# Putting the MLP and the second FFN of a hybrid attention / delta-rule layer off by one block

## The diff under test

In iteration t the MLP and the second FFN are now those of block t - 1 (s in the new code), and one more iteration follows at the end for the last block's. Their work is spread over the iteration: gate and up products between the tiles of the first FFN, MLP down ahead of the third transpose, FFN tiles in the convolution stage. The pair products of block t, its lanes, the substitution and all of its scan move beside the attention of block t + 1: pair matmuls at unit 4, scan from about unit 8 on, one chunk a unit. The first pass over scores moves from units 13 to 20 to two a unit in units 14 to 17, and that of the next block's fourth part from unit 24 on to unit 25 on. The transposed maxima are sent to the query stacks from ScalarE's DMA queue instead of SyncE's. x2 and z are kept in rings of three and two instead of being copied; the MLP's and second FFN's tiles use banks 4 and 7 instead of 6 and 7. The diff is cut to its core.

```diff
--- before
+++ after
@@ -39,19 +39,20 @@
 PADROW = SROWS + 3
 BIG = 1e30
 LOG_EXP_SET = "natural_log_exp_and_others"
+SILU_SET = "silu_and_others"
 LN_EPS, RMS_EPS, L2_MIN2 = 1e-5, 1e-6, 1e-24
 HALF = FT // 2
 SUB = 32
 SPAN = W + SUB
 VE = DK + 1
 RING = 3
-STEP = 3
-AHEAD = 3
-PASS1 = [(0, s) for s in range(13, 21)] + [(1, s) for s in range(24, 32)]
+BEGIN = 8
+PASS1 = {14: (0, 0, 1), 15: (0, 2, 3), 16: (0, 4, 5), 17: (0, 6, 7)}
+PASS1.update({25 + v: (1, v) for v in range(8)})
 DONE_EARLY = 3
-HOLD_AT = 10
 NEXT_AT = {"rstd": 3, "turn": 6, "queries": 8, "keys": 9, "second": 11, "third": 13}
-TURN_AT = 22
+PAIRS_AT = 4
+TURN_AT = 20
 UPG = HPH // 2
 NG = B * HH
...
+        def x2(n):
+            return x2_ring[:, n % 3]
+        def z(n):
+            return z_ring[:, n % 2]
+        def inner_tile(m, i):
+            if i < HALF:
+                return hid_c[0:m, i]
+            return conv[0:m, 2, (i - HALF) * BT:(i - HALF + 1) * BT]
...
                     next_stacks(n, 3)
                 if front:
-                    pieces_to_dram(t + 2)
-                    sp.wait_ge(pieces_out, (t + 2) * 144 + 144)
-                    next_stacks(t + 2, 0)
-                if following:
-                    load_max(n, 3)
-                if front:
-                    next_stacks(t + 2, 1)
-                    next_stacks(t + 2, 2)
-                    load_max(t + 2, 0)
-                    load_max(t + 2, 1)
+                    pieces_to_dram(n + 1)
+                    sp.wait_ge(pieces_out, n * 144 + 288)
+                    next_stacks(n + 1, 0)
+                    next_stacks(n + 1, 1)
+                    next_stacks(n + 1, 2)
                 if scan:
                     outputs_out(t)
                     outputs_in(t)
                 if front:
-                    load_max(t + 2, 2)
-                    load_residual(t + 2)
+                    load_residual(n + 1)
+                if n + 2 < NB:
+                    load_x(n + 2)
                 if following:
                     to_lanes_dma(n, scan)
-                if t + 3 < NB:
-                    load_x(t + 3)
-                if scan:
-                    sp.wait_ge(out_ready, t + 1)
-                    sp.dma_start(out_v[t:t + 1].rearrange("n p b d -> (n p) b d"), z_c[:]
+                if tail:
+                    sp.wait_ge(out_ready, t)
+                    sp.dma_start(out_v[t - 1:t].rearrange("n p b d -> (n p) b d"), x2(t - 1)
                                  ).then_inc(out_stored, 16)
...
@@ -669,6 +670,10 @@
                 if n * NG + g >= 2:
                     act.wait_ge(m_in[slot(n, g - 2)], turns(n, g - 2) * 48)
                 act.copy(m_rows[:, g % 2], max_bank[0:3 * HPH, 0:W]).then_inc(m_copied, 1)
+                act.wait_ge(m_copied, n * NG + g + 1)
+                for j in range(3):
+                    act.dma_start(q_stack[MROW + j:MROW + j + 1, slot(n, g)], m_rows[j * HPH:(j + 1) * HPH, g % 2, :]
+                                  ).then_inc(m_in[slot(n, g)], 16)
             def exp_of(n, u):
                 act.wait_ge(scores2, n * N_UNITS + u + 1)
...
+            def body(t, scan=True, tail=True, following=True, front=True):
                 nonlocal steps
                 steps = 0
-                n = t + 1
-                if scan and not following:
-                    hold(t)
+                n, s = t + 1, t - 1
                 if following:
                     attention(n, scan, front)
-                    ffn_start(n)
-                    ffn(n, 0, FT)
+                elif scan:
+                    pairs_out(t)
+                if tail:
+                    y_scale(s)
+                if following:
+                    norm_a(n, 1)
+                if tail:
+                    turn_c(s, 1)
+                    nc.scalar.preload_act_table_set(SILU_SET)
+                    gate_of(s, 0)
+                    gate_of(s, 1)
+                    gate_of(s, 2)
+                if following:
+                    turn_a(n, 2)
+                for pair in range(FT // 2):
+                    if following:
+                        relu_a(n, 2 * pair)
+                        relu_a(n, 2 * pair + 1)
+                    if tail and pair < IT - 3:
+                        gate_of(s, 3 + pair)
+                if tail:
+                    nc.scalar.preload_act_table_set(LOG_EXP_SET)
                 if following:
                     norms_z(n)
                     turn_a(n, 3)
                     beta_exp_of(n)
                     raw_of(n, 0)
                     raw_of(n, 1)
+                if tail:
+                    norm_c(s)
                 if front:
-                    max_rows(t + 2, 2)
+                    max_rows(n + 1, 2)
                 if following:
                     raw_of(n, 2)
+                    if scan:
+                        output_squares(t)
+                        output_rstd(t)
+                    nc.scalar.preload_act_table_set(SILU_SET)
+                if tail:
+                    turn_c(s, 2)
+                if following:
+                    silu_twice(n, 0)
+                if tail:
+                    relu_c(s, 0)
+                    relu_c(s, 1)
+                if following:
+                    silu_twice(n, 1)
+                if tail:
+                    relu_c(s, 2)
+                    relu_c(s, 3)
+                if following:
+                    silu_twice(n, 2)
+                    nc.scalar.preload_act_table_set(LOG_EXP_SET)
+                    l2_norms(n)
+                if tail:
+                    for i in range(HALF, FT):
+                        relu_c(s, i)
                 if scan:
-                    output_squares(t)
-                    output_rstd(t)
-                    y_norm(t)
-                if scan:
-                    turn_c(t, 1)
-                if following:
-                    silu_twice(n, 0)
-                if scan:
...
-        MAX_AT = {4 * AHEAD + STEP * s + STEP - 1: (dn, (DONE_EARLY * UPG + at) % N_UNITS) for at, (dn, s) in enumerate(PASS1)}
-        PIECES_AT = {4 * AHEAD + STEP * 21 + k: (0, 3, k) for k in range(4)}
-        OUT_AT = {4 * AHEAD + STEP * s + 1: g for g, s in enumerate((11, 19, 27))}
-        FRONT_AT = {4 * AHEAD + STEP * s: what for s, what in ((1, "vars"), (3, "apply"))}
-        CUTS = (4 * AHEAD + STEP * N_UNITS) // 4, 28, 29, NC_
+            body(NB, scan=False, following=False, front=False)
+        MAX_AT = {}
+        for step, (dn, *vs) in PASS1.items():
+            for at, v in enumerate(vs):
+                MAX_AT[4 * (step - BEGIN) + 1 + 2 * at] = (dn, v + (0 if dn else DONE_EARLY * UPG))
+        PIECES_AT = {4 * (18 - BEGIN) + k: (0, 3, k) for k in range(4)}
+        OUT_AT = {4 * (step - BEGIN) + 2: g for g, step in enumerate((11, 19, 27))}
...
+            def body(t, has_scan=True, tail=True, following=True, front=True):
                 nonlocal steps
                 steps = 0
-                n = t + 1
+                n, s = t + 1, t - 1
+                if front:
+                    norm_next_vars(n + 1)
                 if has_scan:
-                    scan(t, AHEAD, CUTS[0], following, front)
+                    til_first(t)
+                if front:
+                    norm_next_apply(n + 1)
+                if has_scan:
+                    pair_scale(t)
+                    for j in range(C - 1):
+                        til_column(t, j)
+                if has_scan:
+                    scan(t, 0, CUTS[0], following, front)
                 else:
                     other = None
...
+                    if has_scan:
+                        step = second_terms(i, step)
+                    if tail and 3 + i < IT:
+                        act_of(s, 3 + i)
+                if has_scan:
+                    second_sums(step)
+                if following:
+                    second_residual(n)
                 if front:
-                    max_unit(t + 2, 2 * UPG)
-                    max_unit(t + 2, 2 * UPG + 1)
+                    max_unit(n + 1, 2 * UPG)
+                    max_unit(n + 1, 2 * UPG + 1)
                 if following:
                     z_of(n)
                 if front:
                     for u in range(2 * UPG + 2, 3 * UPG):
-                        max_unit(t + 2, u)
-                if has_scan:
-                    second_outputs(terms)
-                if front:
-                    max_pieces(t + 2, 2)
+                        max_unit(n + 1, u)
+                    max_pieces(n + 1, 2)
+                if tail:
+                    third_residual(s)
                 if following:
                     beta_of(n)
-                if following:
...
+            def ffn_c_up(n, lo, hi, following):
                 for i in range(lo, hi):
                     if i == 0:
                         pe.wait_ge(feat_c_ready, n * 2 + 2)
+                        if following:
+                            pe.wait_ge(beta_exp, n + 3)
```

(114 more changed lines are left out.)

292 lines of the change are left out of this document (129 added, 163 removed).

## The program it belongs to

```python
x = x + attn_a(layernorm(x))      # 32 heads of 8, keys of the last 128 positions, softmax, @ Wo.T
x = x + ffn(layernorm(x))         # relu(x @ w_up + b_up) @ w_down + b_down, inner 1024,
                                  # weights dequantised from 4 bits, plus a rank-16 product
x = x + attn_b(layernorm(x))      # below
x = x + ffn(layernorm(x))         # the same FFN again

def attn_b(x):
    h = rms(x)
    q, k, v = (silu(silu(causal_dwconv(h @ W.T, taps4))) for each of q, k, v)
    q, k = l2norm(q), l2norm(k)                       # per head of 8
    beta = sigmoid(h @ Wbeta.T)
    # for every position t, per head, state S is 8 x 8:
    #   err = S k_t - v_t;  S = S - beta_t err k_t^T;  o_t = S q_t
    x = x + rms(o) @ Wout.T
    h2 = rms(x)
    return x + silu(h2 @ Wgate.T) * (h2 @ Wup.T) @ Wdown.T       # inner 704
```

## Where the time went without the edit

| | before |
|---|---|
| median of three runs | 1532.42 us |
| the profiled execution, its own time | 1531.66 us |
| its span | 1529.9 us |
| mean granted TensorE clock over the span | 0.836 of full speed |
| TensorE busy | 1123.7 us (73%) |
| VectorE busy | 927.0 us (61%) |
| ScalarE busy | 504.9 us (33%) |
| GpSimd busy | 174.2 us (11%) |
| a steady block, start of attention to start of the next attention | 170.4 us |

### Its profile

One profiled execution on the slowest core, in us unless ns is written; L12 is line 12 of the kernel. 1 busy time (PEld: TensorE's weight loads), 2 busy tenths in 40 slices (PEclk: granted clock), 3 DMA queues, 4 the chain that ended last, 5 costly groups with the idle time before them and its releaser, 6 DMA issues.

```text
span 1529.9 us, 22243 instructions
## 1 busy us (share of the span) xinstructions
PE 1123.7 (73%) x8586; PEld 744.0 (49%) x8600; DVE 927.0 (61%) x2425; ACT 504.9 (33%) x1043; POOL 174.2 (11%) x251
## 2 busy tenths in 40 slices
PE   5487748687878788787878787878878787676037
PEld 3154515364646555455645554556546554454025
DVE  3613367683758566683768476864768476637831
ACT  1042334234432434224432434334422533242011
POOL 2000000300021000401030000300030003001300
PEclk9588868788979799788988799889988898779559
DMA  9425023401241023401241024201241021001000
GB/s 292 56 39 48 5 68 45 42 22 55 31 54 18 22 69 49 38 22 55 31 54 17 22 69 58 29 22 55 44 48 17 21 64 9 1 14 62 0 14 7
DMA packets 112490, 64.57 MB, mean 42 GB/s; under 512 B 49473, under 2 KB 106753, under 8 KB 112385
## 3 DMA queue, kind: packets, MB, share of 16 engines
q1 hardware_dynamic: 109328, 58.01, 21.9%
q10 hardware_dynamic: 3056, 5.15, 1.1%
HBM read 45.55 MB, written 17.17 MB: 41 GB/s over the span
## 4 chain that ended last, share of the span: by engine, by line
PE 50%; DVE 19%; DMA 11%; SPq 10%; ACT 6%; issue 5%; POOL 1%; DVEq 0%; ACTq 0%; POOLq 0%
PE bank L1624 6%; PE bank L1373 5%; PE bank L1365 5%; PE bank L1475 5%; PE bank L1549 5%; DMA k_stack<-k_pieces 4%; DMA q_stack<-m_rows 4%; DVE conv L1006 4%; PE bank L1647 4%; PE bank L1455 3%; PE bank L1426 3%; PE bank L1345 3%; SPq L369 2%; PE bank L1460 2%; SPq L367 2%
## 5 line engine op out<-in xcount | busy, mean ns | idle before, releaser
L675 ACT ACTIVATE probs<-bank 128x512 f32<-128x512 f32 x256 | 152.0, 597 | 301.9 <-PE bank L1460 301.4
L935 DVE TENSOR_REDUCE mx<-bank 128x2 f32<-128x320 f32 x256 | 121.3, 487 | 152.3 <-PE bank L1426 146.9
L1475 PE MATMUL bank<-probs,v_ext 128*9 128x128 f32 x2048 | 169.5, 288 | 21.4 <-ACT probs L675 16.2
L1421 PE MATMUL bank<-edge_mask,identb 128*128 128x64 bf16 x512 | 62.9, 208 | 121.2 <-DMA k_stack<-k_pieces 82.9
L334 POOL TENSOR_TENSOR lane_buf<-state,q_l 128x128 f32<-128x128 f32 x128 | 86.0, 701 | 401.9 <-DVEq L1138 401.9
L1177 DVE TENSOR_TENSOR hid_c<-bank,probs 128x256 f32<-128x256 f32 (+1 forms) x48 | 19.6, 421 | 163.3 <-ACT probs L792 99.4
L1421 PEld LDWEIGHTS bank<-edge_mask,identb 128*128 128x128 bf16 x512 | 32.7, 100 | 174.5 <-DMA k_stack<-k_pieces 93.4
L1475 PEld LDWEIGHTS bank<-probs,v_ext 128*9 128x9 f32 x2048 | 85.1, 93 | 63.8 <-issue 19.2
L1455 PE MATMUL bank<-tri_mask,identb 128*128 128x512 bf16 x256 | 107.1, 418 | 11.3 <-DMA q_stack<-m_rows 10.6
L1113 DVE TENSOR_TENSOR lane_buf<-state,til 128x128 f32<-128x128 f32 x256 | 102.7, 401 | 18.0 <-POOL lane_buf L559 10.1
L1460 PE MATMUL bank<-q_stack,k_stack 128*128 128x128 bf16 x1024 | 106.7, 231 | 0.0
(11 more groups left out here) (158 smaller groups left out, 1791.0 us busy)
## 6 DMA issues: line engine op xcount, KB each, us to landing
k_stack<-k_pieces SPq DMA_DIRECT2D x192, 64.0 KB
q_stack<-q_pieces SPq DMA_DIRECT2D x192, 32.0 KB
q_l<-lane_q SPq DMA_DIRECT2D x8, 512.0 KB, 4.0
k_l<-lane_k SPq DMA_DIRECT2D x8, 512.0 KB, 4.7
q_pieces<-conv SPq DMA_DIRECT2D x24, 128.0 KB, 2.1
k_pieces<-conv SPq DMA_DIRECT2D x48, 64.0 KB, 2.0
hid<-in_x SPq DMA_DIRECT2D x8, 256.0 KB, 2.8
x_in<-in_x SPq DMA_DIRECT2D x8, 256.0 KB, 2.9
```

What stands on the lines that cost most here:

```text
L675: act.activation(probs[:, u % 2], score_bank[u % 2][:], ACT.Exp, scale=float(DK) ** -0.5).then_inc(exp_done, 1)
L935: dve.tensor_reduce(mx[:, g, 2 * v:2 * v + 2], bank[1 + u % 2][:, 0:2 * SPAN].rearrange("p (h k) -> p h k", h=2), AX.X, ALU.max).then_inc( ...
L1421: pe.matmul(edges[:, :, e * W:e * W + SUB], identb[:], edge_mask[:, e * SUB:(e + 1) * SUB].rearrange("p (o s) -> p o s", o=1) .broadcast_t ...
L1475: last = pe.matmul(bank[5][row:row + VE, col:col + W], v_ext[:, b, kb, h, :], probs[:, u % 2, (hp * 2 + kb) * W:(hp * 2 + kb + 1) * W], st ...
```

## Timing with the edit

Faster: a run takes 5.3% less time than it did.

The changed kernel takes 1449.42 us (median of four runs, 1441.13 to 1460.5) against 1531.34 us for the kernel before in the same comparison: a ratio of 0.9465, 95% interval 0.9393 to 0.9537. It is 82 us faster, less than half of the 172 us that were forecast, and outside the forecast range.

The account below looks back on a forecast made before the run. TensorE, held up about 34 us per 170.4 us block by one chain of work, was the bound. 1532 - 105 (five complete blocks) - 45 (first scan block) - 12 (start) - 30 (last attention block) + 20 (end) = 1360 us, range 1310 to 1435.

Parts of the forecast that it names:

- TensorE's idle time per block: Steady blocks: TensorE's idle time falls from 34 to about 13 us, 149 us for each of five complete blocks, 105 less.
- just fits: Attention: about 10 us of substitution moves in where VectorE is busy 48.06 of 71.50 us, leaving it little slack.
- the way to lose everything: Attention: VectorE's scan ends late, output scaling and maxima behind it hold TensorE some 25 us per block; 1550 us.
- most of the 11.1 us: Attention: early maxima a step later and their rows off SyncE's queue free most of the key-stack waits.
- The end: After the last attention, 109 us before: pairs, lanes, substitution and three more scan chunks precede MLP and FFN; about 20 more.
- the last block with attention: Block with no following front end: perhaps 140 us instead of 170, 30 less.
- The start: First block with a scan lacks deferred work, about 125 us instead of 170; start loses pairs and substitution, 12 less.

## Review

### Why the prediction was wrong

The direction was right, the size was not: 172 us forecast, 82 measured.

**The main cause of the gain.** The second FFN now fills the convolution stage, and attention takes its place beside VectorE's chain of pair products (inner products of the keys and queries of four positions) and substitution (within each chunk of four). In the kernel before attention did not wait for that chain: the second FFN stood between, and the substitution was over at 904.2 us, ahead of the first scores at 910.35:

```profile
903.63 0.56 DVE L1077 TENSOR_TENSOR til<-til,hid 128x384 f32<-128x384 f32 x1
910.35 0.38 PE L1455 MATMUL bank<-tri_mask,identb 128*128 128x512 bf16 x1
```

With the FFN gone from there, attention has to start beside the chain, or nothing is won. With attention held back until pair products and substitution are done, and MLP and second FFN still put off by one block, the kernel took 1523.84 us, a ratio of 0.9923 to the kernel before, where the whole change has 0.9465; a steady block took 170.7 us, against a mean of 161.4 for the five complete blocks of the changed kernel and 170.0 for those of the kernel before. TensorE waited 62.3 us in seven blocks for the substitution. So the deferral and the early start of attention give the gain together; the early start without the deferral was not tried.

**The step that failed: TensorE's idle time per block.** The prediction let it fall from 34 us to about 13, kept 136 us of work, and so made 149 us of a block's 170.4. In the five complete blocks idle time fell from 33.8 to 29.8 us on average and work from 136.2 to 131.6, so a block took 161.4 us: 43 us less for the five instead of 105. The idle time was thus missed by 17 us a block, and 4.6 of these were hidden by luck: the same products took less time, at a granted clock of 0.91 instead of 0.87, a gain that the prediction did not have. The forecast took away the waits seen before, 11.1 us for key stacks and 3.1 for pair products, and those nearly went. It put too little in their place. In one block read closely (30.4 us idle, 34.1 before) there were 8.0 us for maxima (2.3 before), 7.3 for the rows that carry maxima into the query stacks (0.9 before) and 2.5 for the second FFN's input (0.7 before), and the 4.1 us for the MLP's input were still 3.6. Attention grew from 72.1 to 79.5 us.

**What makes the new waits for maxima.** The prediction had said that VectorE's work "just fits" in attention, and had named as the way to lose everything a scan (the chunks of the delta rule on VectorE, one after another) that ends late and holds back the maxima queued behind it, 25 us per block. That happened on a smaller scale, 42.4 us of waits for maxima in the five blocks or 8.5 each, and for another reason than a late start: taking the 6 us of substitution ahead of the scan away altogether shortened a block by 0.7 us (161.4 to 160.7), so the amount of VectorE's work there isn't the limit. Where the maxima stand is a good part of it. One whole chunk of 1.43 us was tied to each of the last eight units of the pass that finds the row maxima, and VectorE stood idle for 6.8 us at the first of them with those eight chunks still to do. It waited for scores from TensorE, which itself stood for the maxima rows until 720.88 us, 2.7 us before VectorE went on. With the maxima set two instructions apart, behind four chunks that need nothing from TensorE, the kernel took 1428.39 us (ratio 0.9311) and a block 157.3 us. That accounts for 4.1 of the 12.4 us by which a block missed. The Trainium skill, PSUM — Partial Sum Buffer, section "Engine vs sequencer instructions", says that VectorE's queue is strictly first in, first out; the trace agrees: the chunks behind the waiting reduction had all that they needed, and none ran in the 6.8 us.

**The maxima rows.** The fourth part's rows land 48.6 us after the start of attention at 672.3 us (TensorE goes on at 720.88), and before the change did so after 48.9 (740.5 and 789.40). Before, TensorE reached that point through a 9.0 us wait for key stacks, so only 0.9 us was put down to the rows. The timeline of TensorE in the kernel before:

```profile
787.83 0.29 PE L1421 MATMUL bank<-edge_mask,identb 128*128 128x64 bf16 x2 [8.96 <-DMA k_stack<-k_pieces]
789.40 0.61 PE L1455 MATMUL bank<-tri_mask,identb 128*128 128x512 bf16 x1 [0.89 <-DMA q_stack<-m_rows]
```

and in the changed kernel:

```profile
720.88 0.61 PE L1495 MATMUL bank<-tri_mask,identb 128*128 128x512 bf16 x1 [7.27 <-DMA q_stack<-m_rows]
```

With the first wait gone the second took most of its place. Freeing "most of the 11.1 us" was therefore a sum over one of two waits that end at nearly the same time. Holding back the 13 loads of the next block's second part until the rows had landed, with the denser maxima, changed a block from 157.3 to 156.6 us on average, and four of the five not at all; what makes the rows take up to 10.3 us stays open. Sending them from SyncE's queue instead of ScalarE's raised TensorE's wait for them from 43.6 to 65.2 us and left the time of a block nearly as it was (160.7 us). ScalarE is then free of the three issues of 0.5 to 0.6 us, and TensorE's waits for the MLP's input, which ScalarE makes, fell from 23.2 to 13.1 us. The Trainium skill, DMA: Bandwidth & Descriptors, section "Issuing engines are not separate DMA queues", says that DMAs of either queue run on the same 16 engines, and that a second issuer saves the issuing time only; the traces agree in that a row's landing is 10.3 us at the longest from ScalarE's queue and 9.4 with the same kernel sending it from SyncE's.

**The end.** Forecast as 20 us longer for the end, and 30 us shorter for the last block with attention, -10 together; it came to +14. The sum of the two before, 280 us, was split wrongly at 1421 us: TensorE's last product of that iteration ended at 1408.9, so it was 159 and 121 and not 170 and 109. After the change the last block with attention took 136 us (1156.4 to 1292.2) where 140 were forecast, and the end 157.6 where 129 were. So the end's term is the one that missed, by 29 us. The forecast gave no time of its own to the deferred MLP and FFN of the block before, which now stand in the last iteration. In VectorE's program the MLP's products stand behind the last scan, so TensorE waited 44.3 us at the third gate tile, and MLP down and FFN then ran alone from 1363 to 1394 us. With those products moved between the chunks the end became 10 us shorter in the profiled execution (157.6 to 147.7), though the totals, 1444.18 and 1449.42 us, are not apart beyond their intervals. The rest went into waits inside the scan, where VectorE stood for gates (12.7 us in all) and for MLP down (up to 6.1 us at once), and into the outputs' trip through the DMAs, which the FFN no longer covered (13.6 us of TensorE's time).

**The start** came out close: 57 us less forecast up to the attention that follows the first scan's iteration, 51 measured where the products with the values begin and 57 by the first scores. The forecast's reason, that no deferred work is there yet, fits this and was not tested by itself.

What stays open is some 8 of the 12.4 us per block: the waits for the MLP's and FFN's inputs (3.6 and 2.5 us), for the squares of the outputs (2.3) and for the maxima rows (7.3) are there to be seen, but none of them was removed by itself.

### What to carry to other kernels

When work is moved away from where it covered another engine's chain, as the second FFN here, something else has to run beside that chain: without it 74 of the 82 us were lost. Before summing the waits that a reordering removes, look for the next event that releases the same engine: here a 9.0 us wait hid a second one that ended 1.6 us later. When filler work is interleaved on an engine that runs in program order, place each instruction that waits for another engine behind as much ready work as there is; the same instructions in another order gave 21 us (4.1 in each of five blocks). Give the deferred stage its time in the last iteration too: here it made the end 29 us longer than forecast.

### What the runs showed of the hardware

A row transfer of 4 KB lands in 1.6 us at best and 1.7 at the median in the changed kernel, and in 10.3 us at the longest, while stack loads are being issued beside it; holding back half of the loads issued around it hardly changed that (10.2 us at the longest with denser maxima, 9.8 with the loads held back as well). The granted TensorE clock over the span rose as idle time fell: 0.836 before, 0.869 after, 0.853 with attention held back, 0.880 with denser maxima. That goes with part of the gain: TensorE's busy time fell from 1123.7 to 1098.5 us over the span, and in a complete block from 136.2 to 131.6 us, which is over half of what the block gained.
